# The experts' output bias in a mixture of experts: VectorE adds it from broadcast rows in place of TensorE products with ones

### What is the reference?

```python
def _moe_layer(x, rw, rb, g, b, w1, b1, w2, b2):
    logits = jnp.einsum('bsh,he->bse', x, rw) + rb
    probs = jax.nn.softmax(logits, axis=-1)
    vals, idx = jax.lax.top_k(probs, K)                      # K = 2 of 4 experts
    vals = vals / vals.sum(axis=-1, keepdims=True)
    ...                                                      # xhat: x with mean 0 and variance 1
    xe = xhat[None] * g[:, None, None, :] + b[:, None, None, :]
    h = jax.nn.gelu(jnp.einsum('ebsh,ehf->ebsf', xe, w1) + b1[:, None, None, :], approximate=False)
    y = jnp.einsum('ebsf,efh->ebsh', h, w2) + b2[:, None, None, :]
    expert_out = x[None] + y
    comb = jnp.einsum('bsk,bske->bse', vals, jax.nn.one_hot(idx, E, dtype=x.dtype))
    return jnp.einsum('bse,ebsh->bsh', comb, expert_out)
```

### Which lines change?

The bias rows of all four layers are loaded into all 128 partitions, once, and scaled by one VectorE instruction a layer. In each unit one VectorE instruction adds the bias row to the whole output in PSUM and writes it to a new SBUF tensor `y_biased`; the four accumulating instructions read that tensor. The product with `ones` of each tile is gone, and TensorE may write an output bank again once the addition of two units earlier is done (before: the accumulation).

```diff
-        b2_raw = [sb(f"b2_raw{i}", [P, EXPERTS * P]) for i in range(LAYERS)]
-        b2_parts = [sb(f"b2_parts{i}", [P, EXPERTS * P], f16) for i in range(LAYERS)]
+        b2_rows = [sb(f"b2_rows{i}", [P, EXPERTS * P]) for i in range(LAYERS)]
+        y_biased = sb("y_biased", [P, CT, P])
...
             for l in range(LAYERS):
-                sp.wait_ge(b2_cleared, l + 1)
-                for row in (0, BR):
-                    sp.dma_start(b2_raw[l][row:row + 1, :], b2[l:l + 1, :]).then_inc(b2_loaded, 16)
+                sp.dma_start(b2_rows[l][:, :], b2[l:l + 1, :].to_broadcast([P, EXPERTS * P])).then_inc(b2_loaded, 16)
...
-            for l in range(LAYERS):
-                nc.gpsimd.memset(b2_raw[l][:, :], 0.0).then_inc(b2_cleared, 1)
...
             def output_bias(l):
 
                 if l == 0:
-                    dve.wait_ge(b2_loaded, 16 * 2 * LAYERS)
-                rows = slice(0, P)
-                step(V.tensor_scalar(b2_raw[l][rows, :], b2_raw[l][rows, :], WS, None, mul))
-                step(V.tensor_copy(b2_parts[l][rows, :], b2_raw[l][rows, :]))
-                V.tensor_tensor(b2_parts[l][BR:BR + 1, :], b2_raw[l][BR:BR + 1, :], b2_parts[l][BR:BR + 1, :], sub).then_inc(b2_ready, 1)
+                    dve.wait_ge(b2_loaded, 16 * LAYERS)
+                V.tensor_scalar(b2_rows[l][:, :], b2_rows[l][:, :], WS, None, mul).then_inc(b2_ready, 1)
...
+                if u == 0:
+                    dve.wait_ge(b2_ready, LAYERS)
+                V.tensor_tensor(y_biased[0:TP], tiles_of(4 + e % 2), b2_rows[l][0:TP, None, e * P:(e + 1) * P].to_broadcast([TP, CT, P]),
+                                add).then_inc(bias_added, 1)
+                dve.wait_ge(bias_added, u + 1)
                 for i in range(CT):
...
-                    last = V.scalar_tensor_tensor(out=yt if e < EXPERTS - 1 else y_grp[0:TP, i, :], in0=bank[4 + e % 2][0:TP, i * P:(i + 1) * P],
+                    last = V.scalar_tensor_tensor(out=yt if e < EXPERTS - 1 else y_grp[0:TP, i, :], in0=y_biased[0:TP, i, :],
                                                   scalar=cs, in1=yt, op0=mul, op1=add)
...
                 if not (is_int(u) and u < 2):
-                    pe.wait_ge(acc_done, u - 1)
+                    pe.wait_ge(bias_added, u - 1)
                 for i in range(CT):
                     dst, toks = bank[4 + par][0:TP, i * P:(i + 1) * P], slice(i * TP, (i + 1) * TP)
-                    mm(dst, ones_h[:, :], b2_parts[l][:, e * P:(e + 1) * P], True, False)
                     for q in range(FT):
                         w = slice((e * FT + q) * P, (e * FT + q + 1) * P)
-                        mm(dst, h_hi[par][:, q, toks], w2_hi[s][:, w], False, False)
+                        mm(dst, h_hi[par][:, q, toks], w2_hi[s][:, w], q == 0, False)
...
-                    if start and e == 1:
-                        pe.wait_ge(b2_ready, LAYERS)
```

More of the change, by code:

```diff
@@ L207, in flamingo_block @@
         w_split, b1_mm, b1_copied, b1_turned, b1_done = (sem(n) for n in ("w_split", "b1_mm", "b1_copied", "b1_turned", "b1_done"))
-        b2_cleared, b2_loaded, b2_ready = sem("b2_cleared"), sem("b2_loaded"), sem("b2_ready")
+        b2_loaded, b2_ready, bias_added = sem("b2_loaded"), sem("b2_ready"), sem("bias_added")
         hid_mm, gelu_done, hhi_done, hlo_done = sem("hid_mm"), sem("gelu_done"), sem("hhi_done"), sem("hlo_done")
@@ L222, in flamingo_block @@
         LN_SLOT = (0, 1, 0, 1, 2)
-        BR = 32
         def chunk(c):
```

### What did one profiled run look like?

One profiled execution on the slowest core, in us unless ns is written; L12 is line 12 of the kernel. 1 busy time (PEld: TensorE's weight loads), 2 busy tenths in 40 slices (PEclk: granted clock), 3 DMA queues, 4 the chain that ended last, 5 costly groups with the idle time before them and its releaser, 6 DMA issues.

```text
span 910.9 us, 36619 instructions
## 1 busy us (share of the span) xinstructions
PE 854.8 (94%) x16188; PEld 629.5 (69%) x16188; DVE 619.3 (68%) x1191; ACT 583.4 (64%) x787; POOL 597.9 (66%) x878
## 2 busy tenths in 40 slices
PE   4899999999999999999977868999999999999997
PEld 3567777777776777777753336877777777777876
DVE  6656666666666666666644656688778877887765
ACT  3656566666666666666644538777677767777774
POOL 6656675676566567566691557998878887886110
PEclk9999999999999999999999899999999999999999
DMA  8012112212211221221010000010101010000000
GB/s 295 34 37 70 62 46 71 71 37 71 71 49 60 71 69 39 71 71 37 4 58 38 1 1 1 1 48 0 48 1 48 0 47 2 2 0 2 12 11 20
DMA packets 10349, 38.33 MB, mean 42 GB/s; under 512 B 1112, under 2 KB 4824, under 8 KB 9184
## 3 DMA queue, kind: packets, MB, share of 16 engines
q1 hardware_dynamic: 9776, 35.39, 11.3%
q10 hardware_dynamic: 432, 0.81, 0.3%
HBM read 35.28 MB, written 0.92 MB: 40 GB/s over the span
## 4 chain that ended last, share of the span: by engine, by line
PE 80%; DVE 11%; ACT 4%; POOL 2%; issue 2%; DMA 1%; SPq 0%; DVEq 0%; ACTq 0%; POOLq 0%
PE psum L1131 69%; PE psum L1238 7%; DVE part_max L849 4%; PE psum L1215 3%; ACT q_region L766 1%; DVE stats L810 1%; DVE q_region L1054 1%; ACT q_region L771 1%; DMA x_tm<-in_x 1%; PE psum L1428 1%; DVE neg L856 1%; POOL ln_scale L385 1%; DVE neg_max L854 1%; ACT q_region L692 1%; DVE y_tm L1074 0%
## 5 line engine op out<-in xcount | busy, mean ns | idle before, releaser
L849 DVE TENSOR_REDUCE part_max<-psum 112x2 f32<-112x1000 f32 x192 | 230.5, 1201 | 132.0 <-PE psum L1131 132.0
L405 POOL TENSOR_TENSOR q_region<-q_region,ones 128x500 f16<-128x500 f32 x96 | 97.7, 1019 | 148.7 <-ACT q_region L625 148.7
L1054 DVE TENSOR_TENSOR q_region<-q_region 128x1792 f16<-128x1792 f32 x64 | 136.0, 2125 | 82.2 <-ACT q_region L771 82.1
L692 ACT ACTIVATE q_region<-psum 125x1792 f32<-125x1792 f32 x96 | 159.7, 1663 | 49.9 <-PE psum L1131 49.9
L766 ACT ACTIVATE q_region<-psum,b_fold 128x448 f32<-128x448 f32 x256 | 145.4, 632 | 70.0 <-PE psum L1131 68.6
L1131 PE MATMUL psum<-q_region 128*112 128x128 f16 (+2 forms) x1920 | 168.5, 246 | 0.0
L1131 PEld LDWEIGHTS psum<-q_region 128*112 128x112 f16 (+1 forms) x1920 | 128.3, 124 | 31.3 <-issue 0.8
L771 ACT CAST q_region<-q_region 128x1792 f16<-128x1792 f32 x64 | 107.9, 1686 | 2.0
L1131 PEld LDWEIGHTS psum<-q,q_region 32*125 32x125 f32 x3072 | 105.4, 184 | 0.5 <-issue 0.3
L1131 PE MATMUL psum<-q,q_region 32*125 32x112 f32 x3072 | 105.0, 268 | 0.1
L1238 PE MATMUL psum<-q_region 125*32 125x56 f32 x6144 | 102.2, 215 | 1.1 <-ACT q_region L692 0.8
(11 more groups left out here) (179 smaller groups left out, 1650.5 us busy)
## 6 DMA issues: line engine op xcount, KB each, us to landing
t<-in_ctx_t SPq DMA_DIRECT2D x32, 750.0 KB, 4.3
w_raw<-in_w SPq DMA_DIRECT2D x8, 1024.0 KB, 4.8
x_tm<-in_x SPq DMA_DIRECT2D x4, 224.0 KB, 7.0
out<-x_tm SPq DMA_DIRECT2D x4, 224.0 KB, 2.5
squares_s<-in_squares ACTq DMA_DIRECT2D x1, 576.0 KB, 5.1
dense_s<-in_dense SPq DMA_DIRECT2D x1, 512.0 KB, 11.6
rows_s<-in_rows ACTq DMA_DIRECT2D x1, 201.0 KB, 7.5
b_raw<-in_b SPq DMA_DIRECT2D x8, 2.0 KB
```

The lines of the kernel that those rows point to most:

```text
L405: T(k16[par][:, keys], k32[par][:, keys], ones32[:, 0:1].to_broadcast([P, KW]), mul).then_inc(k16_done, 1)
L692: nc.scalar.activation(probs[ring][0:KP, :, :], psum[0:KP, 0:STRIPS, 0:QW], ACT.Exp).then_inc(prob_done, 1)
L849: V.tensor_reduce(out=part_max[0:PAIR, st:st + 2, r], in_=psum[0:PAIR, 5:7, 0:KW], axis=AX.X, op=ALU.max).then_inc(max_read, 1)
L1054: V.tensor_tensor(h_lo[par], h32[par], h_hi[par], sub).then_inc(hlo_done, 1)
```

### How fast was the old version?

| | |
|---|---|
| median of three runs | 914.74 us |
| the profiled execution, its own time | 913.32 us |
| its span in the profile | 910.9 us |
| TensorE busy, whole span | 854.8 us (94%) |
| VectorE busy | 619.3 us (68%) |
| ScalarE busy | 583.4 us (64%) |
| GpSimd busy | 597.9 us (66%) |
| share of the chain that ended last | PE 80%, DVE 11%, ACT 4%, POOL 2% |
| granted TensorE clock | 0.99 |

### Did it help?

New time over old: 1.015, so slower.

The changed kernel takes 928.12 us (median of 4 runs, 923.32 to 931.48) against 914.14 us before (4 runs). The ratio is 1.015, with a 95% interval of 1.0116 to 1.0185: slower by 14 us where 906 us was forecast. Its four runs are two pairs, 923.32 and 925.00 us at a mean granted clock of 0.984, and 931.24 and 931.48 us at 0.973. The profile is of 931.48 us (span 929.6 us), and the profile before of 913.32 us, so differences between the two profiles are some 4 us larger than those of the medians.

What follows compares the result with a forecast made beforehand. TensorE was taken to set the expert stage's pace. Gains of 5.4 us in routed groups, 3.6 us in the last four and 0 to 1 us from bias preparation summed to 9 us: 906 us predicted, range 899.5 to 915 us.

Steps and rivals of the forecast that it cites:

- What a removed product is worth: Expert stage, TensorE: each product with ones costs the path about 0.0555 us; 16 a group give 0.89 us, 14.2 us over 16 groups.
- the step before it: Expert stage: TensorE sets the pace, busy for all of 22.00 us against 17.96 us for VectorE.
- The length of the addition: VectorE, once per unit over 112x512 f32 values from PSUM: 0.73 us with its wait, 2.9 us a group.
- the routed groups would keep half of their gain: About 12 routed groups: the addition delays a low part and partly TensorE, leaving 12 x 0.45 = 5.4 us.
- a low part behind the ranking that waited for nothing: VectorE at 777.85 us: no wait before this low part, so the addition delays it; another low part waits 2.18 us.
- The way to a slower kernel: Accumulating instructions reading SBUF beside busy GpSimd stretch by 0.1 us each; VectorE 22.7 us in 12 groups, kernel 920 us; slower 0.12.
- a lighter preparation of the bias: Preparation of the bias: may give 0 to 1 us, an estimate without a row.

### Why was the prediction wrong?

The forecast was 906 us; the kernel took 928.1 us against 914.1 us before.

**The main cause.** In 12 of the 16 groups the routing of the next layer is worked out beside the experts. In these routed groups the longest chain runs through VectorE as well as TensorE, and the change lengthened it by two things: an addition of 0.68 us in every unit, and accumulating instructions whose second tensor moved from PSUM to SBUF, where they are held up while GpSimd works (mean 410 ns and up to 1,325 ns each; 341 ns and at most 347 ns before). With the products gone and neither of the two the kernel took 904.0 us; with the addition alone, made in place in PSUM, 912.8 us; with the SBUF source alone 911.5 us; with both 928.1 us. The two cost 8.8 and 7.5 us singly, and 24.1 us together (10, 9 and 26 us by the ratios to the runs beside them). They do not fall in the same places. In a plain routed group (one without a fold of the hidden bias, and not directly behind the first of a layer) the addition alone gives all of it: 21.51 us without either, 22.48 us with the addition alone, 22.48 us with both. With the addition there, the SBUF source costs 3.1 us in each of two groups in which VectorE also folds a bias of the next layer, 1.6 to 1.7 us in each of the three that follow the first group of a layer, and 3.5 us in the first group of all. With the same VectorE program but nearly no weight splitting on GpSimd for two of the layers it took 910.7 us, and a plain routed group there 20.81 us in place of 22.48 us: without that work on GpSimd the addition fits beside TensorE.

**What a removed product is worth: right, where TensorE sets the pace.** The forecast was 0.0555 us for each, 0.89 us a group. In the last layer a group took 20.76 us before and 19.87 us after, which is 0.89 us. The last group of all gave nothing (19.22 us after 18.86 us): behind a wait of 1.89 us the granted clock was 0.51 there, and in the run with the addition in place, where it stayed at 1.00 behind the same wait, this group took 17.98 us. In the routed groups the step before it failed, that TensorE sets the pace and is free to use what is taken away: with no addition at all they went from 22.06 only to 21.51 us. With the products put back into the changed kernel they took 22.59 us and not 22.48 us, and the kernel 929.7 us. That small difference is in part luck: the products lengthened TensorE's part of the chain by 0.45 us, about half of their 0.89 us, and a shorter stretch by GpSimd took 0.34 us off VectorE's part.

**The length of the addition: right.** Forecast 0.73 us with its wait, measured 0.68 us and a gap of 0.03 to 0.04 us.

**The failed step: the routed groups would keep half of their gain (12 x 0.45 us).** It compared sums over a group: 20.9 us of VectorE work against 21.1 us of TensorE work. But the instructions of a group are tied by waits, and what counts is the longest chain: products (9.0 us), gelu and cast (4.0 us), low part, addition, accumulation, ranking, next low part (9.5 us with the small gaps of the whole chain), 22.5 us in all. In 22 us of such a group VectorE was busy for 19.83 us and TensorE for 20.69 us: neither is full, and the chain through both has no slack. The row that told it stood in the forecast, a low part behind the ranking that waited for nothing. So the addition ahead of that low part goes into the group's length, whatever the mean load of VectorE (21.51 us without it, 22.48 us with it); instead of a gain of 0.45 us a plain routed group lost 0.42 us.

**The way to a slower kernel: right in what is stretched, wrong in where it costs, and too low a chance.** The forecast named the stretch by GpSimd, with 0.1 us an instruction, 22.7 us for each of 12 groups and 920 us, and gave all slower outcomes 0.12. The mean stretch was 0.07 us, but it is not spread: in the unit ahead of the ranking four instructions took 2.12 us in place of 1.11 us. A plain routed group took 22.48 us, the same as with the addition alone; the price lay in the groups that the forecast did not tell apart. The kernel before showed such stretches in the ranking (0.89 and 1.22 us for instructions that take 0.23 us undisturbed), whose operands both lie in SBUF, and none in the accumulation, which read PSUM. That was reason enough for a much larger chance. The Trainium skill states this as a rule: a VectorE instruction with two SBUF inputs contends with a GpSimd instruction that reads SBUF ("SBUF — State Buffer", section "Who interferes with whom"). The runs agree: same instruction and same addition, 344 ns from PSUM and 410 ns from SBUF. The page also has the later of the two blocked until the other has ended (section "SBUF: two separate sides"); here one accumulating instruction that started 0.08 us after a GpSimd weight instruction of 1.16 us took 1.24 us and ended 0.15 us after it, and one GpSimd instruction that started 0.08 us after a low part of 2.03 us took 2.27 us in place of 0.45 us.

**What the forecast did not see: the fold of the hidden bias, twice.** VectorE does it behind an accumulation and a comparison, and TensorE waits for it. Both grew, so TensorE waited 3.08 us (1.38 us with the addition in place), and in the 3.3 us behind the wait its granted clock was 0.53: 48 products took 4.29 us in place of 2.89 us. That group took 27.61 us and not 24.13 us. With only the fold moved ahead of the accumulation it took 24.49 us, and the kernel 921.7 us, 6.5 us less. Of the 7.8 us by which the two causes together exceed their sum, the two groups with the fold hold 6.4 us in the profiles.

**A second thing it did not see: a GpSimd instruction held up by VectorE.** In the first group of the experts TensorE waited 2.21 us for a GpSimd instruction that took 2.27 us in place of 0.45 us, and the granted clock behind it was 0.51. It is part of the 4.8 us that this group lost. The SBUF source alone brought the same wait (2.13 us, the clock at 1.00 behind it); the addition in place did not.

**A term without a row.** The forecast's 0 to 1 us for a lighter preparation of the bias rests on no run, and none shows it: the first gelu of the experts came at 547.5 us before, and at 547.1 to 551.2 us in the seven profiles with the new preparation.

**What stays open.** With the addition in place a plain routed group is still 22.48 us: the two ranking instructions took 1.29 and 1.22 us in place of 0.56 us each. So the delay by GpSimd moves to the next instruction with two SBUF operands. Why the group comes out at the same length either way is not shown. Nor is it shown what separates a wait of TensorE behind which the clock falls from one behind which it does not.

### What carries over to other kernels?

Don't compare the busy sums of two engines over a loop: find the stretch of the queue without idle time, and charge the new instruction to the chain through it. Before an operand is moved from PSUM to SBUF, see whether the instruction then has two SBUF tensors and what GpSimd does meanwhile; an addition in place in PSUM did the same work and the kernel took 15 us less. If an engine's wait for a small, late result grows, move that result forward in the queue first: that alone gave 6.5 us here. And see which small instructions of GpSimd another engine waits for: a long VectorE instruction with two SBUF inputs that starts just ahead of one holds it up as well (2.27 us in place of 0.45 us here).

### What was not expected of the hardware?

- Two causes of 8.8 and 7.5 us cost 24.1 us together, mostly in two groups: TensorE's wait for the fold grew from 1.38 to 3.08 us, and the 48 products behind it took 4.29 us in place of 2.89 us. Behind the waits of 3.08 and 3.07 us the granted clock was 0.53 and 0.52 over 3.3 us, behind one of 1.38 us it stayed at 1.00.
- The same wait is not always followed by the same clock. In the last group TensorE waited 1.89 us in both the changed kernel and the one with the addition in place; the next 48 products took 4.13 us in the first, with the granted clock at 0.51 from 921.2 to 924.7 us, and 2.89 us at 1.00 in the second.
- A stretch that is removed from one instruction can reappear in the next: 2.04 us for the accumulation and 0.56 and 0.56 us for the ranking became 1.14, 1.29 and 1.22 us, and the group kept its 22.48 us. Before the change the three were 1.11, 0.89 and 1.22 us.
- The 3.7 us that the changed profile loses before the first gelu (551.17 us against 547.52 us) are not a fixed cost of the change. Seven profiles have the same setup and attention as the changed kernel, and reached their first gelu at 547.05, 547.16, 547.23, 548.59, 549.19, 551.03 and 551.17 us. But in all seven the granted clock from 20 to 40 us was 0.83 to 0.91, while DMA moved 97 to 115 GB/s; in the one profile of the kernel before it was 1.00, at 37 GB/s. Whether the longer load of the bias rows has a part in this, and what sets one execution apart from the next, stays open.
